# The wide one-hot of an edge routing, written in two pieces instead of one

### What does this kernel compute?

```python
def _graph_conv(h, s, d, W, b, norm_src, norm_dst):      # layer 0, twice
    h = h * norm_src
    m = jax.ops.segment_sum(h[s], d, num_segments=N)
    m = m * norm_dst
    return m @ W + b
...
    h = jnp.einsum('nd,od->no', x, W) + b                # layer 1
    msgs = edge_weight[:, None] * h[edge_src]
    agg = jax.ops.segment_sum(msgs, edge_dst, num_segments=N_NODES)
    return jax.nn.relu(agg)
...
    x = _layernorm(x + _L0_gnn_ref(x, src, dst, ...), axis=-1)
    x = _layernorm(x + _L1_gnn_ref(x, L1_gnn_W, L1_gnn_b, edge_weight, src, dst), axis=-1)
    x = _layernorm(x + _L2_gnn_ref(x, edge_index_t, L2_gnn_kernel), axis=-1)   # attention by cosine, grouped by src
    x = _layernorm(x + _L3_gnn_ref(src, dst, x, edge_attr_16, node_vec, ...), axis=-1)   # four heads
```

### What does the change do?

Each wide one-hot of 1760 numbers is written by two instructions of 880 numbers each. The second one raises the semaphore that TensorE waits for. Nothing else differs.

```diff
                                 n = route_column(t, c, k)
                                 if not first or slot_used(k):
                                     dve.wait_ge(routed.handle, routed.at(slot_free(t, c, k)))
-                                dve.tensor_scalar(tile_hots[slot_of[k]], space["tiles_h"][:, :], tile_of[:, bass.ds(first_column + n, 1)], None,
-                                                  ALU.is_equal).then_inc(tile_hot_set.handle, 1)
+                                for a in (0, KT // 2):
+                                    ins = dve.tensor_scalar(tile_hots[slot_of[k]][:, a:a + KT // 2], space["tiles_h"][:, a:a + KT // 2],
+                                                            tile_of[:, bass.ds(first_column + n, 1)], None, ALU.is_equal)
+                                ins.then_inc(tile_hot_set.handle, 1)
```

### Where does the old version spend its time?

How to read it: one execution, slowest core, us unless ns; L and a number is a source line. 1 busy time by engine, 2 the same in 40 slices (tenths; PEclk the granted TensorE clock), 3 DMA queues, 4 the chain that set the end, 5 groups by cost and what they waited for, 6 DMA issues and landing times. The chain is left out here.

```text
span 13541.9 us, 289043 instructions
## 1 busy us (share of the span) xinstructions
PE 9953.9 (74%) x54305; PEld 6360.8 (47%) x54306; DVE 8841.1 (65%) x34040; ACT 4344.9 (32%) x15653; POOL 8756.9 (65%) x8833
## 2 busy tenths in 40 slices
PE   4645555558888888688888864777777578888887
PEld 4423333343333333444444433555555356666666
DVE  5556656666666666666666666777777667777777
ACT  0000000024444444333333322333333156666653
POOL 0067777757777777377777752777777267777750
PEclk5555555559999999799999986988998578888889
DMA  0133333322222222122222211222222334444430
GB/s 22 43 91 80 80 80 80 80 80 75 74 74 74 74 74 74 40 51 51 51 51 51 50 42 33 54 54 54 54 54 54 40 98 107 107 107 107 107 79 19
DMA packets 622432, 903.90 MB, mean 67 GB/s; under 512 B 309406, under 2 KB 448958, under 8 KB 622133
## 3 DMA queue, kind: packets, MB, share of 16 engines
q0 software_dynamic: 367040, 816.32, 24.2%
q1 hardware_dynamic: 255348, 87.11, 2.5%
HBM read 845.50 MB, written 59.83 MB: 67 GB/s over the span
## 5 line engine op out<-in xcount | busy, mean ns | idle before, releaser
L1395 DVE TENSOR_TENSOR sums<-sums,bank 128x128 f32 (+3 forms) x8800 | 2777.2, 316 | 3129.5 <-PE bank L1275 2897.2
L1184 POOL DMA_INDIRECT conv_got<-rows_conv,conv_record x3520 | 3524.2, 1001 | 1285.7 <-issue 976.3
L1275 PE MATMUL bank<-conv_got,conv_hot 128*128 128x128 bf16 (+1 forms) x10560 | 1451.5, 261 | 1106.7 <-issue 551.6
L1184 POOL DMA_INDIRECT msg_got<-rows_msg,msg_record x1760 | 1817.6, 1033 | 673.4 <-issue 532.0
L1184 POOL DMA_INDIRECT cos_got<-rows_cos,cos_record x1760 | 1671.4, 950 | 820.7 <-issue 499.7
L1184 POOL DMA_INDIRECT gat_got<-rows_gat,gat_record x1760 | 1681.2, 955 | 543.1 <-issue 419.6
L1275 PEld LDWEIGHTS bank<-conv_got,conv_hot 128*128 128x128 bf16 x10560 | 765.0, 110 | 1956.1 <-issue 882.6
L1275 PE MATMUL bank<-gat_got,gat_hot 128*128 128x260 f32 x3520 | 1358.8, 473 | 35.8 <-DVE gat_got L1384 5.8
L1248 PE MATMUL bank<-sums,cos_hotT 128*128 x3520 | 946.0, 355 | 397.5 <-ACT cos_hotT L1436 291.9
L1275 PE MATMUL bank<-msg_got,msg_hot 128*128 128x128 f32 x3520 | 850.7, 324 | 388.4 <-DMA msg_got<-rows_msg,msg_record 321.9
L1458 ACT ACTIVATE gat_got<-gat_got 128x64 f32<-128x64 f32 x3520 | 1024.7, 341 | 0.0
(11 more groups left out here) (351 smaller groups left out, 20479.9 us busy)
## 6 DMA issues: line engine op xcount, KB each, us to landing
conv_got<-rows_conv,conv_record POOLq DMA_INDIRECT x3520
msg_got<-rows_msg,msg_record POOLq DMA_INDIRECT x1760
cos_got<-rows_cos,cos_record POOLq DMA_INDIRECT x1760
gat_got<-rows_gat,gat_record POOLq DMA_INDIRECT x1760
rows_gat<-gat_rows_rows SPq DMA_DIRECT2D x98, 130.0 KB, 2.0
rows_conv<-first_part SPq DMA_DIRECT2D x14, 672.0 KB, 4.4
conv_record<-records_dst SPq DMA_DIRECT2D x440, 16.0 KB
rows_cos<-cos_rows_rows SPq DMA_DIRECT2D x98, 65.0 KB, 1.9
```

The costliest lines, as they stand in the source:

```text
L1184: pool.indirect_dma_start(out=got[:, s, 0:width], out_offset=None, in_=rows, in_offset=bass.IndirectOffsetOnAxis(ap=record[s // HU][:, s % ...
L1275: ins = pe.matmul(bank[banks[s % len(banks)]][:, 0:right.shape[-1]], left, right, start=i == 0, stop=i == split - 1, skip_group_check=spli ...
L1395: dve.tensor_tensor(row, row, bank[banks[s % len(banks)]][:, 0:row.shape[-1]].unsqueeze(1), ALU.add).then_inc(added.handle, 1)
```

### How fast was the old version?

| what | us |
|---|---|
| median of 3 runs | 13518.02 (13514.6 to 13518.74) |
| profiled execution, its own time | 13543.97 |
| profiled execution, span | 13541.9 |
| VectorE busy in the span | 8841.1 (65%) |
| GpSimd busy in the span | 8756.9 (65%) |
| TensorE busy in the span | 9953.9 (74%) |
| second convolution, 3060 to 5440: TensorE, VectorE, GpSimd busy | 2044.93, 1448.14, 1846.32 of 2380.00 |
| message walk, 5670 to 8010: TensorE, VectorE, GpSimd busy | 1963.35, 1447.89, 1806.94 of 2340.00 |

### What was predicted before the run?

GpSimd's gathers were taken to bound both wide one-hot walks. About 105 us of their 329 us of waits was to be saved, with VectorE's added 419 us counted as none, giving 13415 us, range 13345 to 13520.

### What happened to the run time?

New time over old: 0.9849, so faster.

| | before | after |
|---|---|---|
| median, us | 13516.66 (13514.6 to 13518.74) | 13312.69 (13310.79 to 13313.86) |
| ratio | | 0.9849, 95% interval 0.9832 to 0.9866 |
| profiled span, us | 13541.9 | 13310.7 |
| second convolution, first gather's start to last one's end, us | 2392 | 2270 |
| message walk, first gather's start to last one's end, us | 2354 | 2269 |

The kernel became 204 us (1.5%) faster. The two walks with the wide one-hot are shorter by 122 and 85 us in the profile, 207 us in all. The profiled execution before was some 25 us longer than its timed ones, so that the spans differ by a little more.

What follows compares the result with a forecast made beforehand.

Steps and rivals of the forecast that it cites:

- GpSimd is the bound: Second convolution and message walk: GpSimd's gathers set the pace, 1847.1 us busy plus 534.0 us before them filling 2380 us.
- a gather gets in between the pieces: Both wide one-hot walks: a gather is let go between the two 880-number pieces, saving 33 to 165 us.
- The rival: Same walks: second piece follows without gap, 932 ns hold, waits times 1.80, at worst 264 us; chance of slower 0.17.
- VectorE's added work costs nothing: Same walks: 238 ns more per one-hot, 419 us over 1760, counted as none because gathers don't wait for VectorE.
- The size of the saved wait: Gathers of both walks: 33 to 165 us saved by the cut, about 105 us taken.
- the waits of 329 us: Gathers' excess over 950 ns: 104 and 83 ns on 1760 each, 183 us second convolution plus 146 us message walk.
- the sum of the squares of the held lengths: Rule for a gather's expected wait in both walks once the one-hot is cut: ratio 0.90 or 0.50.
- the whole instruction holds: Case in both walks: each piece holds gathers for its full 466 ns, wait ratio 0.90, low end 33 us saved.
- only its width does: Case in both walks: only the one-hot's width holds gathers, wait ratio 0.50, high end 165 us saved.

### Why was the prediction right in its direction and too small?

**What was measured, and its cause.** The change made the kernel 204 us faster (13516.66 to 13312.69 us) because GpSimd's gathers, which set the pace of the second convolution and the message walk, wait less for VectorE's wide one-hot. Their means fell from 1054 to 985 ns and from 1033 to 985 ns, which over 1760 gathers each is 121 + 84 us. The longest delay halved, from 454 to 222 ns. With two instructions cut at 1744 and 16 numbers, the long one first, the kernel took 13506 us, a ratio of 0.999; with four pieces of 440 it took 13225 us. And gathers that start equally far behind the one-hot, 150 to 175 ns, lasted 1333 ns in the median before and 1102 ns after. So it is the shorter hold where the gather meets it, and not the second instruction, that gains.

**That GpSimd is the bound: right.** Gathers and the time before them filled the whole stretch, before (1847.1 + 534.0 of 2380 us) and after (1733.2 + 535.8 of 2269 us). What the gathers lost in length, the walks lost in time.

**That a gather gets in between the pieces: right.** The rival, two pieces that hold as one for 932 ns and cost up to 264 us, would have made the longest gather longer. It fell from 1403 to 1168 ns.

**That VectorE's added work costs nothing: right in effect, too large in size.** 419 us more of busy time was estimated, and 162 us came, since the pieces took 447 ns in place of 466 (median) and overlap by about 80 ns: 0.80 us for both against 0.68 for one. Little of it was to be paid: with the cut at 1744 and 16, VectorE was busy for 186 us more than before, and the kernel took no longer (ratio 0.999).

**The size of the saved wait: wrong.** The prediction took the waits of 329 us, let them go with the sum of the squares of the held lengths, took about the middle between 0.90 (the whole instruction holds) and 0.50 (only its width does), and so saved about 105 us. 205 us were saved; the waits, counted, fell from 339 to 138 us, a ratio of 0.41. That put the forecast of 13415 us, range 13345 to 13520, too slow. Two parts of this term were mis-sized.

The first is the held length. No gather was delayed by more than 454 ns in the second convolution, though the one-hot takes 679 ns. Two rows of the timeline before show why. Start us, duration us, engine, line, operation:

```profile
6499.28 0.72 DVE L1328 TENSOR_SCALAR msg_tile_hot<-sums 128x1760 f16<-128x1760 f16 x1
6499.35 0.95 POOL L1184 DMA_INDIRECT msg_got<-rows_msg,msg_record  x1 [0.30 <-issue]
...
6501.70 0.68 DVE L1328 TENSOR_SCALAR sums<-sums 128x1760 f16<-128x1760 f16 x1
6501.85 1.34 POOL L1184 DMA_INDIRECT msg_got<-rows_msg,msg_record  x1 [0.30 <-issue]
```

A gather 0.07 us behind the one-hot is not delayed, one 0.15 us behind it is delayed by 0.39 us. In the first case it is the one-hot that waits, and takes 0.72 us: counted in the trace before, the one-hots with a gather 75 to 100 ns behind them took 734 ns in the median, against 679 ns for all. So a gather that starts up to about 0.1 us behind the one-hot still comes first, and the one-hot holds a gather up for at most 454 of its 679 ns. That hold goes with the width: the longest delays were 454, 338 and 222 ns with a longest piece of 1760, 1320 and 880 numbers. This could have been read before: the longest gathers, beside the median, give the held length. By it the ratio is 0.50 and the saving 165 us. The Trainium skill says in "SBUF — State Buffer", section "Who interferes with whom", that VectorE in a two-port mode and GpSimd exclude each other for the whole instruction, and that whichever issues first blocks the other. That one blocks the other, either way round, agrees with the trace here; "whole" does not, by the profile's durations, with 454 ns of 679. In which mode the one-hot runs, no run here shows.

The second is that gathers were taken to start at any moment with equal chance. They don't. Counted in the trace before, 770 of the 1760 wide one-hots had a gather that started 100 to 300 ns after them; an even spread over a pace of about 1350 ns would give some 260. The gathers that started there waited 289 of the 339 us. They met the one-hot early in its hold and waited for most of it, and the wait of such a gather goes with the length of the first piece rather than with the squares. With the cut at 1320 and 440 numbers the kernel took 13412 us, about half of the gain, as the first piece's length alone gives it (three quarters of the length, half of what halves save); the squares gave 13364 us. With the same lengths the other way round, 440 first, it took 13290 us (ratio 0.9843 against 0.9922). And a piece of just 16 numbers first, which leaves a hold of 1744 numbers but begins it about 140 ns later, gave 134 us, most of it in the message walk.

**What stays open.** Why gathers start just behind the one-hot was not tested. The order of the work suggests that gather, product, addition and one-hot follow one another at fixed distances, so that the two stay in step. With 16 numbers first, the later hold helped the message walk more than the second convolution (105 against 25 us of its gathers' busy time), since in the second convolution more gathers came to start in the later hold (430 against 264 started 200 to 500 ns behind the first piece). What moved them there was not tested.

### What carries over to other kernels?

Where GpSimd's gathers set the pace, look at the shortest, median and longest of them. If the longest stand well above the median, see in the timeline whether an instruction of VectorE runs just before each of the long ones. If so, the difference is about the length of its hold; take several of the longest, as a single one can stand apart (1677 ns here with 16 numbers first, where the next was 1427 ns). Cut that instruction; if VectorE has time to spare, cut it into more than two (four pieces gave 13225 us where two gave 13313). Before you use a law of averages on such waits, count in the timeline when the waiting instruction starts against the one that holds it: in a loop the two are often in step, and then the order of a short and a long piece (13290 against 13412 us) counts as much as their lengths.

### What did the runs show of the hardware?

- A wide one-hot of VectorE (16-bit, SBUF to SBUF) delays a gather's issue on GpSimd by up to 454 ns for 1760 numbers, 338 for 1320 and 222 for 880, out of instructions of 679, 565 and 447 ns (medians; the delays are those of the second convolution, and the message walk's are up to 11 ns longer). 128 partitions by 16 numbers still take about 230 ns.
- It works the other way round too: a wide one-hot with a gather 75 to 100 ns behind its start took 734 ns in the median in place of 679.
- GpSimd gets in between two such instructions that VectorE runs back to back, although the second starts about 80 ns before the first ends.
- A gather can be held up at its end too. In the timeline with 16 numbers first, a gather that starts 0.20 us before the pair of pieces lasts 1.13 us and ends 0.12 us after the pair:

```profile
4006.79 1.13 POOL L1184 DMA_INDIRECT conv_got<-rows_conv,conv_record  x1 [0.30 <-issue]
4006.99 0.81 DVE L1329 TENSOR_SCALAR conv_tile_hot<-sums 128x16 f16<-128x16 f16 x2
```

The Trainium skill states in "SBUF — State Buffer", section "A bandwidth-pool intuition that's wrong (but worth ruling out)", that such a transfer is blocked until VectorE's end and about 115 ns more. This gather agrees, with 0.12 us. Those that meet the one-hot near their own start end 0.82 us after it.
